# Constant matmuls in TensorE's pauses, and a group norm that subtracts the mean first

## The diff under test

TensorE gets a tile of ones and multiplies it by itself into bank 1, which nobody reads then: 10 matmuls ahead of the weights' preparation, 6 behind it, 2 after each of the last moments but one, 4 behind the pooling of the moments, 6 between the centring and the projections, and 3 after each of the late squares of the einsum's result. The group norm keeps the plain mean in column 3, copied by ScalarE from PSUM, and computes (x - mean) * scale in place of x * scale + shift; the VectorE operation that made the shift is gone.

```diff
+BUSY_LOAD, BUSY_RAW, BUSY_GN, BUSY_PROJECT = 10, 6, 4, 6
+        idle = sb("idle", [N, N])
+        BUSY_BANK = 1
...
 (GpSimd and, likewise, VectorE)
                 if k == NORM_DVE:
                     pool.wait_ge(s_gn, L + 1)
-                nc.gpsimd.tensor_scalar(y[:, step_cols(k)], xt[:, step_cols(k)], gn_small[:, 2:3], gn_small[:, 3:4],
-                                        ALU.mult, ALU.add).then_inc(s_y_pool, 1)
+                    pool.wait_ge(s_gscale, L + 1)
+                nc.gpsimd.tensor_scalar(y[:, step_cols(k)], xt[:, step_cols(k)], gn_small[:, 3:4], gn_small[:, 2:3],
+                                        ALU.subtract, ALU.mult).then_inc(s_y_pool, 1)
...
 (TensorE)
+            def keep_busy(matmuls):
+                for _ in range(matmuls):
+                    nc.tensor.matmul(ps[:, BUSY_BANK, 0:N], idle[:, :], idle[:, :], start=True, stop=True)
+
+            pe.wait_ge(s_idle, 1)
+            keep_busy(BUSY_LOAD)
             for L in range(LAYERS):
                 prepare(L)
+            keep_busy(BUSY_RAW)
             pe.wait_ge(s_cst, 16)
             pe.wait_ge(s_ident, 16)
             for L in range(LAYERS):
+                if L > 0:
+                    pe.wait_ge(s_u, STEPS * L)
+                for k in range(5, STEPS):
+                    pe.wait_ge(s_bn, STEPS * L + k)
+                    keep_busy(2)
                 pool_moments(L)
+                keep_busy(BUSY_GN)
                 if L == 0:
                     pe.wait_ge(s_wraw, LAYERS)
                     pe.wait_ge(s_ones, 2)
                 for k in range(STEPS):
                     centre(L, k)
+                keep_busy(BUSY_PROJECT)
                 pe.wait_ge(s_w, 4 * (L + 1))
                 for g in range(GROUPS):
                     project(L, g)
                 for e in range(E_BANKS):
                     einsum(L, e)
+                pe.wait_ge(s_acc_sq, ADDS * L + 1)
+                for e in range(5, E_BANKS):
+                    pe.wait_ge(s_tri_sq, E_BANKS * L + e)
+                    keep_busy(3)
                 tri_to_channels(L, 0)
...
 (ScalarE, gn_std)
                 nc.scalar.activation(gn_small[:, 1:2], ps[:, T_BANK, 2:3], ACT.Sqrt, bias=gn_small[:, 0:1]).then_inc(s_gstd, 1)
+                nc.scalar.activation(gn_small[:, 3:4], ps[:, T_BANK, 0:1], ACT.Copy).then_inc(s_gn, 1)
...
 (VectorE, gn_affine)
                 nc.vector.reciprocal(gn_small[:, 2:3], gn_small[:, 1:2]).then_inc(s_gscale, 1)
-                dve.wait_ge(s_gscale, L + 1)
-                nc.vector.tensor_scalar(gn_small[:, 3:4], mean, gn_small[:, 2:3], -1.0, ALU.mult, ALU.mult).then_inc(s_gn, 1)
...
+            nc.vector.memset(idle[:, :], 1.0).then_inc(s_idle, 1)
             for k in range(STEPS):
                 partition_moments(0, k)
```

More of the change, by code:

```diff
@@ L195, in build @@
         s_eps = sem("s_eps")
+        s_idle = sem("s_idle")
         s_ones = sem("s_ones")
@@ L615, in group_norm @@
                     dve.wait_ge(s_gn, L + 1)
-                nc.vector.tensor_scalar(y[:, step_cols(k)], xt[:, step_cols(k)], gn_small[:, 2:3], gn_small[:, 3:4],
-                                        ALU.mult, ALU.add).then_inc(s_y, 1)
+                    dve.wait_ge(s_gscale, L + 1)
+                nc.vector.tensor_scalar(y[:, step_cols(k)], xt[:, step_cols(k)], gn_small[:, 3:4], gn_small[:, 2:3],
+                                        ALU.subtract, ALU.mult).then_inc(s_y, 1)
             def sum_squares(L, k):
```

## The program it belongs to

```python
def _gn(v):           # mean and variance per channel over all positions
    return (v - m) / sqrt(s + eps)
def conv(z):
    zn = layer_norm(z) * ln_in_g + ln_in_b
    a = sigmoid(zn @ W_ag + b_ag) * (zn @ W_ap + b_ap)
    b = sigmoid(zn @ W_bg + b_bg) * (zn @ W_bp + b_bp)
    g = sigmoid(zn @ W_g + b_g)
    tri = einsum('ikc,jkc->ijc', a, b)
    return g * (layer_norm(tri, ln_out_g, ln_out_b) @ W_z + b_z)
x = x + conv0(_gn(x))
x = x + conv1(_gn(x))
```

## Where the time went without the edit

| | before |
|---|---|
| median of 3 runs | 148.5 us (147.73 to 149.81) |
| profiled execution | 149.19 us, span 147.4 us |
| PE / DVE / ACT / POOL busy | 74% / 77% / 61% / 73% |
| mean granted TensorE clock | 0.915 |
| chain that ended last | DVE 50%, PE 16%, issue 10%, ACT 10% |

### Profiler output for the unedited kernel

How to read it: one execution, slowest core, us unless ns; L and a number is a source line. 1 busy time by engine, 2 the same in 40 slices (tenths; PEclk the granted TensorE clock), 3 DMA queues, 4 the chain that set the end, 5 groups by cost and what they waited for, 6 DMA issues and landing times.

```text
span 147.4 us, 2274 instructions
## 1 busy us (share of the span) xinstructions
PE 108.9 (74%) x752; PEld 92.1 (63%) x752; DVE 113.3 (77%) x210; ACT 90.1 (61%) x180; POOL 108.3 (73%) x113
## 2 busy tenths in 40 slices
PE   0453995579996991999962599478999697399920
PEld 0343995247774991999851599235777596399910
DVE  0596279979999198569998549988999659658993
ACT  3010369999999876345552049998999894934400
POOL 4974968699999967648950763969999994838850
PEclk9999999999999998579999559969999999959985
DMA  5999003967000000000000000699300000000554
GB/s 124 352 357 382 6 0 72 212 145 149 0 0 7 0 0 0 0 0 0 4 0 0 0 0 0 147 144 211 73 0 4 2 0 0 0 4 0 213 198 157
DMA packets 20695, 10.93 MB, mean 74 GB/s; under 512 B 17323, under 2 KB 17579, under 8 KB 20684
## 3 DMA queue, kind: packets, MB, share of 16 engines
q1 hardware_dynamic: 20352, 10.49, 26.2%
q10 hardware_dynamic: 332, 0.30, 0.7%
HBM read 4.50 MB, written 2.10 MB: 45 GB/s over the span
## 4 chain that ended last, share of the span: by engine, by line
DVE 50%; PE 16%; issue 10%; ACT 10%; POOL 6%; DMA 4%; SPq 1%; POOLq 0%; DVEq 0%
DVE ab L640 20%; PE ps L405 7%; DVE ps L703 6%; DVE ss L621 5%; DVE bn L596 5%; DVE zn L630 4%; PE ps L429 4%; DMA xt<-in_xc 4%; POOL zt L330 3%; POOL zn L337 2%; ACT sig L522 2%; ACT hl L516 2%; PE ps L441 2%; DVE xa L710 2%; ACT L563 2%
## 5 line engine op out<-in xcount | busy, mean ns | idle before, releaser
L419 PE MATMUL ps<-w_pair,zt 128*128 128x320 f16 x256 | 37.9, 305 | 7.5 <-DMA zt<-hl 4.0
L419 PEld LDWEIGHTS ps<-w_pair,zt 128*128 128x128 f16 x256 | 24.6, 99 | 20.5 <-issue 11.2
L640 DVE TENSOR_TENSOR ab<-ps,sig 128x256 f32<-128x256 f32 x64 | 34.7, 608 | 2.1 <-ACT sig L522 2.0
L522 ACT ACTIVATE sig<-ps 128x384 f32<-128x384 f32 x64 | 30.8, 492 | 3.3 <-PE ps L419 0.8
L300 POOL TENSOR_TENSOR hl<-zn,hl 128x496 f16<-128x496 f32 x16 | 17.9, 1132 | 8.8 <-ACT hl L516 8.7
L405 PE MATMUL ps<-cst,y 128*128 128x128 f32 x128 | 20.4, 339 | 3.4 <-DVE y L616 3.4
L337 POOL TENSOR_TENSOR zn<-sig,zt 128x512 f32<-128x512 f32 x16 | 16.5, 1048 | 8.1 <-DVE zt L693 6.2
L405 PEld LDWEIGHTS ps<-cst,y 128*128 128x128 f32 x128 | 20.1, 253 | 3.5 <-issue 1.8
L317 POOL TENSOR_TENSOR xa<-xa,gb 128x512 f32<-128x512 f32 x16 | 21.1, 1319 | 1.3
L311 POOL TENSOR_TENSOR gb<-sig,b_out 128x512 f32<-128x512 f32 x16 | 20.4, 1275 | 0.0
L453 PE MATMUL ps<-w_out,zn 128*128 128x128 f32 x128 | 20.0, 307 | 0.4 <-ACT zn L546 0.2
(11 more groups left out here) (64 smaller groups left out, 140.8 us busy)
## 6 DMA issues: line engine op xcount, KB each, us to landing
xt<-in_xc SPq DMA_DIRECT2D x8, 256.0 KB, 5.3
xa<-in_x SPq DMA_DIRECT2D x8, 256.0 KB, 6.6
out<-xa SPq DMA_DIRECT2D x8, 256.0 KB, 2.0
zt<-hl SPq DMA_TRANSPOSE x16, 2.8
cst<-in_consts ACTq DMA_DIRECT2D x1, 131.0 KB, 4.4
raw<-in_weights ACTq DMA_DIRECT2D x1, 100.0 KB
cst<-in_consts ACTq DMA_DIRECT2D x1, 64.0 KB, 4.9
```

Source lines behind the costliest of these rows:

```text
L419: mm = nc.tensor.matmul(ps[:, pj_bank(g) + i, 0:2 * PROJ], zt[:, p // 2, :], w_pair[:, L, part].rearrange("r b w -> r (b w)"), start=(part ...
L522: nc.scalar.activation(sig[:, p[0]:p[-1] + 1, :].rearrange("q (n b) w -> q n b w", b=2), src[:, :, :, 0:GATES], ACT.Sigmoid).then_inc(s_si ...
L640: nc.vector.tensor_tensor(dst, src[:, :, :, GATES:PROJ], gate, ALU.mult).then_inc(s_ab, 1)
```

## A guess before measuring

Where the change acts, TensorE's first centring steps in each layer, then VectorE, were taken to set the end. 148.5 - 5.3 - 0.3 - 0.4 + 0.3 = 142.8 us, stated as 143.0; range 141.3 to 146.2.

## On the chip

Slower: a run takes 6.0% more time than it did.

The changed kernel took 157.82 us (156.38 to 157.85, 4 runs) against 148.49 us: a ratio of 1.0595, 95% interval 1.0499 to 1.0692. It is slower by 9.3 us; the profiled execution took 157.85 us with a span of 156.0 us, against 147.4 us before. The mean granted clock rose from 0.915 to 0.939.

A forecast was written before the change was run, and what follows sets the result against it.

The forecast's parts named there:

- short chain: Group norm: one VectorE operation of 0.23 us dropped while ScalarE copies the mean; 0.15 us gained a layer, 0.3 in both.
- The fast centring: TensorE's centring in each layer: constants keep 2.4 GHz, a step takes 0.9 us, not 1.82; 2.65 us gained a layer, 5.3 both.
- layer 0's centring as slow: Layer 0's centring: recorded clock 1.00 but same pace as layer 1's at 0.50, so taken as slow too.
- the sums after layer 0's einsum: From layer 0's einsum to the variance's square root: clock low, GpSimd's additions nearly as late; 0.4 us gained at most.
- A second term: Ahead of layer 0's moments: 12 constants at 0.21 us each if fast, end near 11.8 us; 0.3 us lost.
- its way to the slow side: At 9 us: clock still low, constants 0.43 us each, moments 3 us late, later pauses slow; about 151 us; slower 0.04.

## Looking back

### Why the prediction was wrong

It gave 143.0 us (141.3 to 146.2) and 4% for slower; the kernel took 157.82 us.

**The main cause of the measured outcome is GpSimd's subtract.** The new group norm makes GpSimd compute (x - mean) * scale with tensor_scalar, and each of its 12 steps takes 2070 ns in place of 762 (medians). With add of the negated mean in its place and everything else as in the changed kernel the steps were back at a mean of 838 ns (834 before the change) and the kernel took 145.3 us; with the new norm and no constants it took 156.96 us; with the constants and the old norm 144.85 us. In the kernel before, with only its add turned into a subtract and the shift's sign with it (multiply first, subtract second), the steps took 2073 ns and the kernel 158.22 us.

**The step that failed.** The prediction priced the new norm by its short chain alone: one VectorE operation less, 0.3 us gained in both layers. It took for granted that the wide operations cost what they had cost, on both engines. VectorE's did; GpSimd's did not, and it has six of the eight steps of each layer. At 0.76 us a step GpSimd runs ahead of VectorE's loop behind the centring (reduce, reciprocal and scale), which needs 1.30 us a step; at 2.07 us it is behind it and sets the pace, and TensorE waits for it (6.0 us in 8 waits of the centring), whatever its clock. A tail adds to that in layer 0, where GpSimd's weights for layer 1 (28.14 to 30.85 us) and its low parts (what the f16 rounding of the normalized values leaves, 30.85 to 31.96 us) queue behind the norm steps.

The time from the start of VectorE's norm to the start of the einsum, from the traces (einsum start less norm start, us):

| kernel | layer 0 | layer 1 | time |
|---|---|---|---|
| before | 47.95 - 13.16 = 34.79 | 116.78 - 82.05 = 34.73 | 148.49 |
| constants alone | 46.34 - 14.09 = 32.25 | 112.26 - 80.09 = 32.17 | 144.85 |
| norm alone | 53.70 - 13.25 = 40.45 | 124.45 - 87.52 = 36.93 | 156.96 |
| changed | 55.18 - 15.45 = 39.73 | 125.03 - 88.99 = 36.04 | 157.82 |
| changed, add for subtract | 46.19 - 13.94 = 32.25 | 112.79 - 79.75 = 33.04 | 145.3 (one run) |

Against before the changed kernel loses 4.9 us in layer 0's stretch, 1.3 in layer 1's, and 2.3 by a later start (15.45 less 13.16): 8.5 of the 8.6 us between the spans (156.0 and 147.4).

**What held.** The fast centring was forecast at 2.65 us a layer, 5.3 in both: in layer 0 the reduce of the third step was to begin 4.1 us after the norm in place of 6.8, which is 2.7. With the constants alone it began 4.3 us after it (18.37 - 14.09). The stretches of the table shrank by 2.5 and 2.6, and in layer 0 three steps of centring took 2.93 us for 5.47. The Trainium skill, "TensorE: Matmul & The Clock Gate", section "What's actually happening", puts a long idle array at half rate and a sustained busy one at full rate; the trace of that run agrees, with 1.00 granted over layer 1's centring where before it was 0.50, behind a stretch (79.5 to 82.6 us) in which TensorE was busy for 0.39 us. The prediction took layer 0's centring as slow although its stretch is recorded at 1.00, and that held as well: there too the pace nearly doubled. In the sums after layer 0's einsum 0.4 was forecast at most; with the constants alone it took 61.90 - 46.34 = 15.56 us from the einsum to the square root against 15.91, 0.35 gained. The chain shortened by ScalarE's copy was forecast at 0.15 us a layer: from the operation ahead of the square root to the norm's start it is 13.94 - 13.11 = 0.83 us with the mean copied (the kernel with add for subtract) and 14.09 - 13.08 = 1.01 with the shift computed on VectorE (constants alone). With the subtract out of the way the forecast comes close: the kernel with add in its place took 145.3 us in its one run, inside the range and 2.3 us above the 143.0.

**A second term was mis-sized.** The 12 constants between the weights' matmuls and layer 0's moments were to cost 0.3 us, on the condition that they ran at the full clock. In the changed kernel they did not: the stretch from 9.10 to 14.45 us was granted 0.53, the 12 took 5.26 us, and the moments' matmul, whose input was ready at 12.11 us, began at 14.29: 2.2 us lost. The code up to there is the same in the run with the constants alone and in the one with add for subtract, and there the 12 took 4.21 and 4.50 us; the input was ready at 12.24 and 12.47, the matmul began at 12.76 and 12.79, and 0.5 and 0.3 us were lost. So the cost differs between executions, and none of the three ran all 12 fast. The term was summed low as well: 12 at 0.21 us behind the weights' matmuls, which ended at 9.42 us, end at 11.9, and at the pace of a fast einsum stage (2.96 us for 12) at 12.4; that is 0.5 to 1.0 us behind 11.42, when the moments were to be ready for TensorE. The prediction had the slow clock as its way to the slow side, with the moments 3 us late, and in the changed kernel their matmul did begin 2.7 us later than before (14.29 against 11.55). But that makes the smaller part of the loss; without the subtract the kernel is faster all the same. The input itself was ready later than the 11.41 us of the kernel before in all three traces with constants; VectorE's last moment waited there for the load of x, and the runs do not show whether the constants have a part in it.

**The gain does not add to the loss.** The ratios to the kernel before are 0.9735 for the constants alone and 1.0551 for the norm alone, which would add to about 1.029; the two together gave 1.0595. Once GpSimd sets the pace, fast centring has little left to hurry: by the table the constants gain 0.7 and 0.9 us a layer behind the slow norm (39.73 against 40.45, 36.04 against 36.93) in place of 2.5 and 2.6, while the norm of layer 0 begins 2.2 us later (15.45 against 13.25).

### What to carry to other kernels

An algebraic rewrite that looks free can change the cost of the wide operation, not only of the tiny ones: price each new pair of operations on each engine that runs it, and where no row shows the pair, leave room for it. In GpSimd's tensor_scalar write x - m as x + (-m), with the sign put where the small value is made. Constant matmuls help where they fill a wait; ahead of something that the chain needs, count them at the low clock's price until a row shows the full one.

### What the runs showed of the hardware that was not expected

- GpSimd's tensor_scalar on 128 x 512 f32 with two scalars per partition: multiply then add 762 and 768 ns in two kernels, add then multiply 768, subtract then multiply 2070, multiply then subtract 2073 (medians of 12). The Trainium skill, "GPSIMD Engine Reference", section "Elementwise — side-by-side cycle accounting", gives 769 ns for a tight loop over 512 elements, which the quick pairs here match. The fixed part of a subtract's cost and the part per element were not separated. Nor is subtract shown to be the only slow form: tensor_scalar with a multiply alone, 32 or 33 x 128 f32, has means of 590 to 600 ns in these kernels, where a tensor_tensor multiply of 128 x 128 has 390 to 399; no run tests why.
- It is not subtract on GpSimd as such: its tensor_tensor subtract, the low part of 128 x 496 (L300 in the kernel before), has a mean of 1132 ns, less than the 1275 of a tensor_tensor multiply of 128 x 512 (L311), though the shapes and types differ. VectorE's tensor_scalar shows no difference between the four forms (medians of 729 to 736 ns).
- In the changed kernel constant matmuls from 1.05 us on had not brought a lasting full clock by 9 us: the grant was 0.79 from 4.9 to 9.1 us, where TensorE was busy 3.07 of 4.20 us while it waited for weights, and 0.53 from 9.10 to 14.45 us, where it was busy throughout. The same first ten constants took 3.85 us there, 4.20 with the old norm and 4.63 with add for subtract, so the same instructions run at a different pace from one execution to the next.
- The recorded clock is not to be read alone at the start of a trace: in the kernel before, 13.80 to 19.40 us is recorded at 1.00, and the 24 pieces took 5.47 us there, as the 24 in layer 1 at 0.50 (5.50 us), against 2.93 us with the constants.
